# All four pairs of layer 0 scanned first, and new orders for five engines in the head of a two-layer kernel

**Profile.** One profiled execution on the slowest core, in us unless ns is written; L12 is line 12 of the kernel. 1 busy time (PEld: TensorE's weight loads), 2 busy tenths in 40 slices (PEclk: granted clock), 3 DMA queues, 4 the chain that ended last, 5 costly groups with the idle time before them and its releaser, 6 DMA issues.

```text
span 407.4 us, 5165 instructions
## 1 busy us (share of the span) xinstructions
PE 358.6 (88%) x1800; PEld 288.8 (71%) x1800; DVE 284.3 (70%) x612; ACT 270.4 (66%) x383; POOL 45.3 (11%) x59
## 2 busy tenths in 40 slices
PE   0057789768999997899999999999999999999994
PEld 0057327664678885788888888888888888888883
DVE  4999996999844593675948667594866768584423
ACT  4777479898899676375666848565683846566441
POOL 1642981141100000000000000000000000000000
PEclk9998556899999999999999999999999999999999
DMA  7730101000000002311030111102011110000101
GB/s 232 315 103 0 51 2 51 2 1 1 2 2 0 2 6 97 105 51 51 2 99 5 54 51 53 51 5 100 1 54 51 51 53 0 0 2 1 53 0 52
DMA packets 7488, 18.48 MB, mean 45 GB/s; under 512 B 803, under 2 KB 4131, under 8 KB 7206
## 3 DMA queue, kind: packets, MB, share of 16 engines
q1 hardware_dynamic: 7168, 17.96, 13.1%
q10 hardware_dynamic: 294, 0.19, 0.3%
HBM read 17.10 MB, written 1.05 MB: 45 GB/s over the span
## 4 chain that ended last, share of the span: by engine, by line
PE 68%; DVE 19%; ACT 4%; issue 3%; DMA 3%; POOL 1%; DVEq 0%; SPq 0%; ACTq 0%; POOLq 0%
PE psum L1104 30%; PE psum L1084 29%; DVE sums L661 4%; PE psum L1115 2%; PE psum L1128 2%; PE psum L1037 2%; DVE sums L645 2%; DVE sums L646 2%; PE psum L1038 1%; DMA kt<-k_ch_dram 1%; DMA stage<-w_dram 1%; PE psum L1058 1%; DVE small L695 1%; ACT pre L426 1%; DVE xn L681 1%
## 5 line engine op out<-in xcount | busy, mean ns | idle before, releaser
L456 ACT ACTIVATE gs<-psum,cols 128x512 f32<-128x512 f32 x96 | 66.0, 689 | 90.0 <-PE psum L1084 89.7
L1104 PE MATMUL psum<-h_hi,w2s 128*128 128x512 f32 x384 | 118.8, 391 | 4.1 <-DVE h_lo L779 4.1
L1084 PE MATMUL psum<-xt_hi,w1s 128*128 128x512 f32 x384 | 120.7, 395 | 0.2 <-ACT gs L456 0.2
L779 DVE TENSOR_TENSOR h_lo<-gs,h_hi 128x512 fp32r<-128x512 f32 x96 | 65.9, 688 | 47.1 <-ACT h_hi L464 45.9
L1104 PEld LDWEIGHTS psum<-h_hi,w2s 128*128 128x128 f32 x384 | 71.6, 188 | 19.5 <-DVE h_lo L779 5.0
L1084 PEld LDWEIGHTS psum<-xt_hi,w1s 128*128 128x128 f32 x384 | 70.2, 188 | 13.6 <-ACT gs L456 0.3
L1084 PE MATMUL psum<-xt_lo,w1s 128*128 128x512 f32 x192 | 74.9, 390 | 0.0
L1104 PE MATMUL psum<-h_lo,w2s 128*128 128x512 f32 x192 | 74.8, 389 | 0.0
L464 ACT CAST h_hi<-gs 128x512 fp32r<-128x512 f32 x96 | 59.4, 622 | 2.9
L1084 PEld LDWEIGHTS psum<-xt_lo,w1s 128*128 128x128 f32 x192 | 36.0, 188 | 7.6
L1104 PEld LDWEIGHTS psum<-h_lo,w2s 128*128 128x128 f32 x192 | 36.0, 188 | 7.5
(11 more groups left out here) (123 smaller groups left out, 454.3 us busy)
## 6 DMA issues: line engine op xcount, KB each, us to landing
stage<-w_dram SPq DMA_DIRECT2D x24, 512.0 KB, 3.7
w0raw<-w_dram SPq DMA_DIRECT2D x2, 1024.0 KB, 11.4
kt<-k_ch_dram SPq DMA_DIRECT2D x4, 256.0 KB, 6.0
x_tok<-x_tok_dram SPq DMA_DIRECT2D x1, 1024.0 KB, 8.9
out_dram<-xn SPq DMA_DIRECT2D x8, 128.0 KB, 1.8
condb<-cond_dram ACTq DMA_DIRECT2D x1, 128.0 KB, 5.6
b02b<-b_dram SPq DMA_DIRECT2D x1, 128.0 KB, 8.7
cols<-cols_dram ACTq DMA_DIRECT2D x1, 44.0 KB, 2.8
```

The lines of the kernel that those rows point to most:

```text
L456: nc.scalar.activation(gs[:, n % RING], psum[:, n % 2], ACT.Gelu, bias=col(COL_B1, (u // 2) * HK + m)).then_inc(g_ready, 1)
L779: nc.vector.tensor_tensor(h_lo[:, n % RING], gs[:, n % RING], h_hi[:, n % RING].bitcast(F32), ALU.subtract).then_inc(hlo_ready, 1)
L1084: mm = nc.tensor.matmul(psum[:, n % 2], w1s[i % 2][:, c, part, m * P:(m + 1) * P], x[g][:, c], start=(c == 0 and part == 0 and x is xt_hi) ...
L1104: mm = nc.tensor.matmul(psum[:, y_bank(g) + c], w2s[i % 2][:, k, part, c * P:(c + 1) * P], h[:, n % RING], start=(k == 0 and part == 0 and ...
```

**Old kernel.**

| | us |
|---|---|
| median of three runs | 410.33 |
| lowest, highest | 408.20, 412.74 |
| the profiled execution, its own time | 409.18 |
| its span in the trace | 407.4 |
| TensorE busy | 358.6 (88%) |
| VectorE busy | 284.3 (70%) |
| ScalarE busy | 270.4 (66%) |
| GpSimd busy | 45.3 (11%) |

**Reference program.**

```python
def _bi_wkv(r, k, v, w, u, time_emb):          # k and v are the same tensor here
    tf = sigmoid(sum(time_emb, axis=-1))[:, None, None]
    decay = exp(-exp(w))[None, :] * (0.5 + 0.5 * tf[:, :, 0])
    ek = exp(minimum(k, 30.0)); ekv = ek * v
    # a = a * decay + ekv_t, b = b * decay + ek_t, forwards (nf, df) and backwards (nb, db)
    euk = exp(minimum(u[None, None, :] + k, 30.0))
    num = nf + nb - ekv + euk * v
    den = df + db - ek + euk
    return sigmoid(r) * (num / maximum(den, 1e-8)) * (0.8 + 0.2 * tf)
...
def _L0_ffn_ref(x, W1, B1, W2, B2):            # H = 1024
    X1_q, sX1 = quantize_rowwise(X1);  W1_q, sW1 = quantize_global(W1)
    X2 = gelu(int8_matmul_dequant_bias(X1_q, W1_q.T, sX1, sW1, B1), approximate=True)
    X2_q, sX2 = quantize_rowwise(X2);  W2_q, sW2 = quantize_global(W2)
    return int8_matmul_dequant_bias(X2_q, W2_q.T, sX2, sW2, B2)
...
def _L1_ffn_ref(x, W1, B1, W2, B2, LN_G, LN_B):
    for i in range(6):
        x = gelu(x @ W1[i].T + B1[i], approximate=False) @ W2[i].T + B2[i] + x
        if i < 5:
            x = layernorm(x) * LN_G[i] + LN_B[i]
...
x = x + _L0_ffn_ref(_L0_cond_ref(x, fside, fside, L0_cond_w, L0_cond_u, cond), ...)
x = x + _L1_ffn_ref(_L1_cond_ref(x, fside, fside, L1_cond_w, L1_cond_u, cond), ...)
```

**Change tried.**

`PAIR` goes from an order that mixes the layers to all four batches of layer 0 and then all four of layer 1, so pair 2 is now (0, 2) and pair 4 is (1, 0). The lists of calls of the head are put in another order on GpSimd, ScalarE, VectorE and TensorE. The operations are the same; one hand-written table load of ScalarE is left out (five to four). The diff whole:

```diff
--- before.py
+++ after.py
@@ -32,7 +32,7 @@
 DEN_MIN = 1e-8
 RSQRT_SEED = 0x5F3759DF
 NEWTON = 3
-PAIR = [(0, 0), (0, 1), (1, 0), (0, 2), (1, 1), (0, 3), (1, 2), (1, 3)]
+PAIR = [(l, b) for l in range(2) for b in range(BATCH)]
 PAIRS = len(PAIR)
 UNITS = GROUPS * NBLK
 RING = 4
@@ -330,32 +330,32 @@
                 nc.gpsimd.tensor_scalar(asx[g][:, ts], amx[g][:, ts], wsc[:, 0:1], None, ALU.mult).then_inc(rows_ready, 1)
 
             add_bias(0)
+            add_bias(1)
+            key_values(2)
+            arguments(3)
+            w_low(0, 0)
+            weights_max()
+            key_values(3)
+            own(2)
+            own(3)
+            row_scales(0)
+            bias_row_low()
+            row_scales(1)
             add_bias(2)
+            w_low(0, 1)
+            hidden_scale(0)
+            w_low(0, 2)
+            hidden_scale(1)
+            own(4)
+            own(5)
+            hidden_scale(2)
+            row_scales(2)
+            hidden_scale(3)
             add_bias(3)
-            add_bias(1)
-            bias_row_low()
-            w_low(0, 0)
-            w_low(0, 1)
-            weights_max()
-            own(2)
-            w_low(0, 2)
-            row_scales(0)
-            key_values(2)
-            row_scales(1)
-            own(3)
-            arguments(3)
-            own(4)
-            hidden_scale(0)
-            hidden_scale(1)
+            own(6)
+            row_scales(3)
             w_low(0, 3)
-            hidden_scale(2)
-            key_values(3)
-            own(5)
-            hidden_scale(3)
-            row_scales(2)
-            own(6)
             own(7)
-            row_scales(3)
             hidden_scale(4)
             hidden_scale(5)
             hidden_scale(6)
@@ -508,60 +508,59 @@
             exps(0)
             condition_exp()
             exps(1)
-            bias_row_high()
             decay_copy()
             tanh0(0)
+            bias_row_high()
+            scale(0)
             tanh0(1)
+            exps(2)
             tanh0(2)
-            tanh0(3)
-            scale(0)
             w_high(0, 0)
-            w_high(0, 1)
+            scale(1)
             nc.scalar.preload_act_table_set("natural_log_exp_and_others")
             seed(0)
-            scale(1)
+            w_high(0, 1)
+            scale(2)
+            exps(3)
+            seed(1)
             w_high(0, 2)
-            scale(2)
-            w_high(0, 3)
+            scale(3)
             w0_integers(0)
-            seed(1)
             w0_integers(1)
-            exps(2)
+            turned_x(0)
+            scale(4)
             seed(2)
-            turned_x(0)
             gelu0(0)
+            scale(5)
             turned_x(1)
-            scale(3)
             gelu0(1)
             quantise(0)
-            scale(4)
             gelu0(2)
+            quantise(1)
             turned(0)
-            exps(3)
-            quantise(1)
+            tanh0(3)
+            turned(1)
+            gelu0(3)
+            tanh1(0)
             quantise(2)
-            tanh1(0)
-            gelu0(3)
             nc.scalar.preload_act_table_set("natural_log_exp_and_others")
             seed(3)
-            turned(1)
             quantise(3)
+            seed(4)
+            scale(6)
             turned(2)
-            scale(5)
-            seed(4)
             tanh1(1)
+            turned(3)
             tanh1(2)
-            scale(6)
-            turned(3)
+            scale(7)
             nc.scalar.preload_act_table_set("natural_log_exp_and_others")
             seed(5)
-            tanh1(3)
             turned_x(2)
-            nc.scalar.preload_act_table_set("natural_log_exp_and_others")
             seed(6)
             gelu0(4)
+            tanh1(3)
+            w_high(0, 3)
             turned_x(3)
-            scale(7)
             gelu0(5)
             x_full(0, 0)
             x_full(0, 1)
@@ -569,32 +568,32 @@
             gelu0(6)
             nc.scalar.preload_act_table_set("natural_log_exp_and_others")
             seed(7)
+            gelu(0, 0)
             turned(4)
             quantise(5)
-            gelu(0, 0)
-            turned(5)
+            h_high(0, 0)
             gelu(0, 1)
             quantise(6)
-            h_high(0, 0)
+            gelu(0, 2)
+            turned(5)
+            tanh1(4)
             h_high(0, 1)
-            tanh1(4)
-            turned(6)
-            tanh1(5)
-            gelu(0, 2)
             gelu(0, 3)
             h_high(0, 2)
             h_high(0, 3)
-            tanh1(6)
             gelu0(7)
+            tanh1(5)
+            turned(6)
             gelu(0, 4)
             quantise(7)
             h_high(0, 4)
+            turned(7)
             gelu(0, 5)
             gelu(0, 6)
-            turned(7)
+            tanh1(6)
+            tanh1(7)
             h_high(0, 5)
             h_high(0, 6)
-            tanh1(7)
             gelu(0, 7)
             h_high(0, 7)
             x_high(0)
@@ -840,94 +839,94 @@
                 nc.vector.scalar_tensor_tensor(undecay, decay, 1.0, onemd, ALU.add, ALU.mult).then_inc(decay_ready, 1)
 
             arguments(0)
+            condition_sum()
             arguments(1)
-            condition_sum()
-            own(0)
             key_values(0)
             decays()
+            own(0)
             key_values(1)
-            own(1)
             forward(0)
+            arguments(2)
+            backward(0)
+            forward(1)
             w0_max(0)
-            backward(0)
+            backward(1)
             w0_max(1)
-            forward(1)
             forward(2)
             reciprocals(0)
-            backward(1)
+            own(1)
             backward(2)
             w0_scales()
             make_ratio(0)
-            arguments(2)
-            w0_quantised(0)
+            forward(3)
             gate_and_quantise(0)
             reciprocals(1)
-            w0_quantised(1)
+            w0_quantised(0)
             make_ratio(1)
+            forward(4)
             gate_and_quantise(1)
-            reciprocals(2)
-            forward(3)
+            forward(5)
+            backward(3)
             hidden_max(0)
-            forward(4)
+            forward(6)
             hidden_max(1)
             hidden_clip(0)
-            backward(3)
+            w0_quantised(1)
+            backward(4)
+            hidden_clip(1)
+            reciprocals(2)
             hidden_max(2)
             x1(0)
             make_ratio(2)
-            backward(4)
-            forward(5)
+            forward(7)
             hidden_max(3)
-            hidden_clip(1)
+            x1(1)
             hidden_clip(2)
-            forward(6)
             reciprocals(3)
             hidden_clip(3)
             make_ratio(3)
-            x1(1)
             backward(5)
+            gate_and_quantise(2)
             x1(2)
-            gate_and_quantise(2)
-            gate1(0)
-            gate1(1)
             reciprocals(4)
+            backward(6)
             x1(3)
             make_ratio(4)
-            backward(6)
+            gate_and_quantise(3)
             reciprocals(5)
+            gate1(0)
             make_ratio(5)
-            gate_and_quantise(3)
+            gate1(1)
+            reciprocals(6)
             gate1(2)
-            forward(7)
-            reciprocals(6)
             gate1(3)
             make_ratio(6)
             backward(7)
             hidden_max(4)
             x_low(0, 0)
             x_low(0, 1)
+            hidden_max(5)
             hidden_clip(4)
-            hidden_max(5)
             hidden_max(6)
             reciprocals(7)
             make_ratio(7)
             x1(4)
             hidden_clip(5)
-            x1(5)
-            hidden_clip(6)
             h_low(0, 0)
             h_low(0, 1)
-            gate1(4)
-            gate1(5)
-            x1(6)
+            hidden_clip(6)
             h_low(0, 2)
             h_low(0, 3)
-            gate1(6)
+            x1(5)
+            gate1(4)
             hidden_max(7)
             hidden_clip(7)
             h_low(0, 4)
+            x1(6)
+            x1(7)
+            gate1(5)
+            gate1(6)
             h_low(0, 5)
-            x1(7)
             h_low(0, 6)
             gate1(7)
             h_low(0, 7)
@@ -1133,25 +1132,25 @@
             sum_num(0)
             sum_den(1)
             sum_num(1)
+            turn_quantised(0)
             sum_den(2)
+            hidden0(0)
             sum_num(2)
-            turn_quantised(0)
-            hidden0(0)
             turn_quantised(1)
             hidden0(1)
+            sum_den(3)
             hidden0(2)
             turn_hidden(0)
             hidden0(3)
             output0(0)
-            sum_den(3)
+            turn_hidden(1)
             sum_num(3)
             sum_den(4)
-            turn_hidden(1)
+            output0(1)
             turn_hidden(2)
-            output0(1)
+            sum_num(4)
             turn_hidden(3)
             output0(2)
```

(23 more changed lines are left out.)

**Forecast.** VectorE was taken to pace the head, TensorE the rest. About 3 us of idle time plus 2 us of stretched operations and table loads, near 5 us of 410.3, gave 405.5 us, range 399.5 to 411.

**Effect.** Change in run time: +0.89%.

The kernel became slower. Medians of 16 runs each: 413.48 us (411.66 to 415.31) against 409.21 us (408.20 to 413.85) for the kernel before. The ratio of the two, made from all the runs and not from the medians, is 1.0089, 95% interval 1.0062 to 1.0116: a loss of 2.5 to 4.7 us. The profiled execution took 414.98 us with a span of 413.2 us.

What follows compares the result with a forecast made beforehand.

Steps and rivals of the forecast that it cites:

- the operations ahead of layer 1's first block were the same: Head, VectorE: same operations before layer 1's first product; only 3.82 us idle and near 5 us of GpSimd stretching winnable.
- 3 us of idle time would be won: Head: about 3 us of VectorE's idle time is won, out of the 3.82 us wait at 66 us.
- the first hidden product some 3 us earlier: Layer 0's hidden tiles: row scales come sooner on GpSimd, so the first hidden product starts an estimated 3 us earlier.
- the first product with W2 would stay near 65 us: End of the hidden tiles: most of the 3 us lead is lost again, so this product stays near 65 us.
- the first GELU gives back the head start of the hidden tiles: ScalarE: seed(2) and a table load before the first GELU lose most of the 3 us lead.
- the 3.82 us wait for the first residual add would be filled: VectorE at 66 us: two scans of pairs 4 to 6 go ahead of the add and fill the wait.
- the forecast gain of the order: Whole kernel: the new order saves near 5 us of 410.3 us, giving 405.5 us.
- the overlap with GpSimd would move rather than go: Head: operations stretched by GpSimd shift; these and table loads together give 2 us.
- fewer table changes would help: ScalarE, head: the new order drops some table loads of 1.28 us each, within 2 us shared with stretched operations.
- The way to the other side that the prediction named: Layer 1's seeds 4 to 6 queue; VectorE waits 2 us a pair; 413 us; slower by over 1% 0.12.

**Why the prediction was wrong.**

**The main cause.** GpSimd is idle for 6.75 us behind its reduction over partitions, the maximum by which layer 0's weights are quantised. The new order puts one product (`ekv` of batch 3) behind that reduction, and puts the fourth forward scan, which needs it, in VectorE's list before the first gate. VectorE, the engine that sets the pace of the head, stood still for 6.91 us. With that one product made on VectorE instead, the kernel took 404.44 us instead of 413.48. With the reduction taken out, the new order gained 8.2 us and the old one 4.1 us, and they ended level within the scatter (405.32 and 405.77 us). So the loss of 4.3 us is what the idle time around the reduction costs the new order beyond the old, and not the order of the later part.

**That the operations ahead of layer 1's first block were the same, and only idle time and stretched operations could be won:** right as far as it went (the lists of four engines changed, those of GpSimd, ScalarE, VectorE and TensorE), but it forgot that idle time can be made. The prediction looked for VectorE's waits in the old order alone, and did not ask which product the new lists put behind a gap that the old trace already showed on GpSimd (6.49 and 6.75 us around the reduction, both marked "issue", time in which the engine waits for no other).

**That 3 us of idle time would be won, with GpSimd's row scales sooner and the first hidden product some 3 us earlier:** this is the step that failed. VectorE's waits from 10 us up to layer 1's first block grew from 4.4 to 11.8 us. The row scales of batch 0 began at 47.78 us instead of 42.95, and the first hidden product at 53.38 us instead of 46.60: 6.8 us later, not 3 earlier. They follow the gate, the gate follows the fourth scan, and the scan was the instruction that waited.

**That the first product with W2 would stay near 65 us:** it went from 63.97 to 74.72 us. Once the scan's wait was taken away it came at 65.44.

**That the first GELU gives back the head start of the hidden tiles, as a seed and a table load stand before it:** right in kind, though there was no head start to give back. From the first hidden product to the first GELU 3.5 us passed before (46.60 to 50.06) and 7.0 after (53.38 to 60.37).

**That the 3.82 us wait for the first residual add would be filled:** in the new order VectorE waited 2.27 us for the second clip at that place instead, and nothing for the add. Four scans of pairs 4 to 6 stood ahead of the add, where the prediction counted two. With `ekv` on VectorE both were gone, and the new order with the reduction still in it took 404.44 us, 1.4% less than the kernel before (ratio 0.9856, 0.9809 to 0.9904). That is not the forecast gain of the order, though. The old order gains 4.1 us too when the reduction goes, and without it the two orders cannot be told apart. What the moved product won is VectorE's wait behind the gap. With the reduction taken out of both, the new order starts its first product with W2 5.4 us later than the old and wins about as much behind it.

**That the overlap with GpSimd would move rather than go:** the forecast counted 2 us for stretched operations and table loads together, and more came. The clip of the first weight took 2.85 us in place of 0.69, as GpSimd split the bias row at that time (49.28 to 52.15 us), but it was the only one left: operations stretched in five places had cost 5.5 us before, and this one cost 2.2. VectorE's busy time fell from 284.3 to 280.9 us. The 3.3 us won here and the 7.4 us lost to waits leave a loss of 4.1, close to the measured 4.3.

**That fewer table changes would help:** ScalarE loaded tables 7 times ahead of layer 1's first block instead of 12, at 1.28 us each, and its busy time fell from 270.4 to 264.7 us. The kernel became slower all the same: ScalarE was idle 10.29 us in front of the fourth scaling, waiting for the scan.

**The way to the other side that the prediction named,** seeds and ratios of layer 1 bunched behind three PSUM banks at 413 us, has nearly the measured time and is not the cause; that they agree is luck. With only the early wait taken away the later part kept its order and the kernel took 404.44 us.

**What stays open.** Of the 9.0 us that the one move gave, the trace puts 5.15 on the earlier first GELU and 4.2 on TensorE's clock, which had been granted at 1.2 GHz from 61.5 us to about 71 us in the slower kernel and at 2.4 GHz in the same work of the faster. In the slower one TensorE had waited 1.17 and 2.18 us just before that fall, in the faster one it had worked on from 51.56 to 62 us. Two more traces of the new order show the same: with the reduction taken out, and with GpSimd's list put in another order, TensorE waited 2.17 and 2.18 us ahead of its second hidden tile, and that tile ran at 1.03 us for two matmuls against 0.59. That the waits caused the falls fits but was not tested, and a wait alone is not enough: the kernel before waited 2.89 us at 162.0 us and kept the full clock. The profiled run of the changed kernel shows one more fall, after a wait of 2.04 us at 165.6 us in the long stage of layer 1, until 173.4 us, which the profile before lacks. Why the new order, freed of the gap, reaches its first product with W2 5.4 us later than the old one was not taken apart.

**What to carry to other kernels.**

Before a list of work is reordered, go through the gaps of every engine that are marked "issue", also of the engine that is busy 11% of the time, and ask of each what will stand behind it in the new order and who waits for that. Here such a gap cost 4 us in one order and 8 in another; a product of 0.7 us belongs on the engine that needs it, if the other engine has such a gap in front of it. When an operation is moved into another engine's idle time, look at what VectorE does at that moment: in one run here a free slot on GpSimd cost VectorE 4.5 us.

**What the runs showed of the hardware that was not expected.**

- GpSimd's reduction over partitions (0.37 us in three traces, 0.63 in one) has 6.5 to 6.8 us of idle time ahead of it in all four traces with it. Behind it the next ordinary operation starts 6.75 us after its end in two traces and 7.50 in a third, though the result is out at once: VectorE used it 0.03 us after the reduction's recorded end. With a plain copy in its place both gaps were gone.
- A one-input fp32 operation of VectorE (128 x 512, SBUF to SBUF) took 2.45 us instead of 0.40 to 0.60 while GpSimd ran a two-input one, and four of 128 x 256 took 3.60 instead of 1.13. Scans with a decay from PSUM beside GpSimd's work kept their 0.66 to 0.69 us. The Trainium skill, page "SBUF — State Buffer", section "SBUF: two separate sides", describes the port pair of the two engines as an exclusive lock that is held for a whole instruction; the trace agrees, since the first operation ended 0.3 us after GpSimd's (17.3 and 17.0 us).
